# Pre-norm decoder layer: mask and query work moved between engines in batches 0 to 2, pairwise first norm, reordered last copies and end

## What was changed

- First norm: x is loaded as two pairs of batches and one group of four; the statistics and the norm of the first four go pair by pair. IDLE goes from 6 to 5. PE turns column block 0 of the first half, then block 1, with a semaphore and an ACT copy for each, and the W_A products of the first half run block by block.
- Batches: POOL makes the mask bias of batch b + 1 ahead of splitting the context of batch b + 2. In batch 2 the split of the second half's queries leaves the DVE: ACT makes the high part, POOL the low one.
- Last batch: ACT copies the turned rows `x3T` of the first half in front of exps 3 and 4 instead of behind them.
- End: the DVE multiplies hidden blocks 2 and 3 ahead of the last addition to `acc`; PE runs the first two `token_down` of chunk 0 before `turn_sum`; all four `add_sum` stand behind the last `hidden_low`.

```diff
--- before.py
+++ after.py
@@ -77,8 +77,9 @@
 LN3_PARTS = (slice(0, BH), slice(BH, B - 1), slice(B - 1, B))
 OUT_PARTS = (slice(0, 2), slice(2, 4), slice(4, 6), slice(6, 7), slice(7, 8))
 LAG = 2
-IDLE = 6
-NORMS = (0, 2, 6, 8)
+IDLE = 5
+NORMS = (0, 3, 7, 9)
+X_PARTS = (slice(0, 2), slice(2, BH), slice(BH, B))
 
 
 def decoder_layer(nc, x, context, mask, square, ff1, ff2, columns, rows, router, gate, up, down, constants, out):
@@ -228,7 +229,7 @@
         three.close()
 
 
-        in_x = [sem(f"in_x{n}") for n in range(2)]
+        in_x = [sem(f"in_x{n}") for n in range(3)]
         in_lnb, in_consts, in_rows, in_ab, in_oc, in_pq, in_kv, in_router = map(
             sem, ("in_lnb", "in_consts", "in_rows", "in_ab", "in_oc", "in_pq", "in_kv", "in_router"))
         in_ff = [sem(f"in_ff{n}") for n in range(2)]
@@ -242,6 +243,7 @@
         pool_step = sem("pool_step")
 
         turned, turned_out = sem("turned"), sem("turned_out")
+        block_turned, block_copied = sem("block_turned"), sem("block_copied")
         idle_ready = sem("idle_ready")
         ab_done, a_ready, b_ready, h_ready = sem("ab_done"), sem("a_ready"), sem("b_ready"), sem("h_ready")
         z_done, z_ready, bsum_ready, oc_ready, u_ready = sem("z_done"), sem("z_ready"), sem("bsum_ready"), sem("oc_ready"), sem("u_ready")
@@ -263,7 +265,7 @@
         st_done, exp_done, pv_done, oT_out, o_turned, o_step, o_read, o_out = map(
             sem, ("st_done", "exp_done", "pv_done", "oT_out", "o_turned", "o_step", "o_read", "o_out"))
         att_consts, wk_ready, wv_ready, ctx_high, ctx_ready = map(sem, ("att_consts", "wk_ready", "wv_ready", "ctx_high", "ctx_ready"))
-        q_shift, p_added, passed = sem("q_shift"), sem("p_added"), sem("passed")
+        q_shift, q_high, p_added, passed = sem("q_shift"), sem("q_high"), sem("p_added"), sem("passed")
 
         x3_float, x3_turned, x3_high, x3_split, lg_done, soft_exp, lg_ready, cw_ready, cwT_done, cwT_ready = map(
             sem, ("x3_float", "x3_turned", "x3_high", "x3_split", "lg_done", "soft_exp", "lg_ready", "cw_ready", "cwT_done", "cwT_ready"))
@@ -364,10 +366,11 @@
         @block.sync
         def _(sp):
             xv = x.rearrange("s (n b) d -> n s b d", n=2)
-            sp.dma_start(xs[:, 0:BH, :], xv[0]).then_inc(in_x[0], 16)
+            for n in range(2):
+                sp.dma_start(xs[:, 2 * n:2 * n + 2, :], xv[0][:, 2 * n:2 * n + 2, :]).then_inc(in_x[n], 16)
             sp.dma_start(consts[:, :], constants).then_inc(in_consts, 16)
             sp.dma_start(cols[:, :], columns).then_inc(in_consts, 16)
-            sp.dma_start(xs[:, BH:B, :], xv[1]).then_inc(in_x[1], 16)
+            sp.dma_start(xs[:, BH:B, :], xv[1]).then_inc(in_x[2], 16)
             sp.dma_start(wsq[:, W_A:W_B + 1, :, :], square[:, W_A:W_B + 1, :, :]).then_inc(in_ab, 16)
             sp.dma_start(wsq[:, W_O:W_C + 1, :, :], square[:, W_O:W_C + 1, :, :]).then_inc(in_oc, 16)
             sp.dma_start(rowv[:, :, :], rows.rearrange("r d -> (r d)").partition_broadcast(P)
@@ -506,8 +509,8 @@
                 bs = bs or slice(part * BH, (part + 1) * BH)
                 pool.tensor_tensor(rstd[:, ln, bs], var[:, ln, bs], nhalf[:, bs], ALU.pow).then_inc(rstd_ready, 1)
 
-            rsqrt(0, 0)
-            rsqrt(0, 1)
+            for n in range(3):
+                rsqrt(0, n, X_PARTS[n])
             def weight_low(n, c):
 
                 hi, lo = ((w1hi, w1lo), (w2hi, w2lo))[n]
@@ -605,10 +608,10 @@
                     pool.wait_ge(rstd_ready, NORMS[2] + 2)
                     pool.tensor_tensor(shift[:, 2, BH:B], shift[:, 2, BH:B], rstd[:, 2, BH:B], ALU.mult)\
                         .then_inc(q_shift, 1)
+                if b + 1 < B:
+                    mask_bias(b + 1)
                 if b + 2 < B:
                     split_context(b + 2)
-                if b + 1 < B:
-                    mask_bias(b + 1)
                 if b == B - 1:
                     split_low(0, 0)
                 if b:
@@ -618,6 +621,10 @@
                 if b == B - 1:
                     rsqrt(3, 0)
                 weigh_rows(b, 1)
+                if b == 2:
+                    pool.wait_ge(q_high, 1)
+                    pool.tensor_tensor(qlo[:, :, half(1)], qf[1][:, :, half(1)], qhi[:, :, half(1)].bitcast(F32),
+                                       ALU.subtract).then_inc(q_ready, 1)
 
             def split_low(e, n):
 
@@ -754,7 +761,9 @@
                 act.wait_ge(in_ff[n], 16)
                 act.activation((w1hi, w2hi)[n][:, c, :], raw[:, n, c * FF:(c + 1) * FF], ACT.Copy).then_inc(ffw_hi, 1)
 
-            turn_out(0, nT[:, :, half(0)])
+            for k, s, done in ((0, block_turned, block_copied), (1, turned, turned_out)):
+                act.wait_ge(s, 1)
+                act.activation(nT[:, k, half(0)], bank[:, TB[0][k], 0:HALF], ACT.Copy).then_inc(done, 1)
             act.wait_ge(in_consts, 32)
             decay(0, 0)
             decay(0, 1)
@@ -901,18 +910,20 @@
                 max_out(b, 1)
                 if b == 2:
                     query_out(1)
+                    act.wait_ge(q_float, 4)
+                    act.activation(qhi[:, :, half(1)], qf[1][:, :, half(1)], ACT.Copy).then_inc(q_high, 1)
                     key_high(b + 2, 0)
                 if not one_more:
                     split_high(0, 1)
                 if b == 1:
                     ln2(B - 1)
                     turn_out(5, x1T[1][:, 0, :])
+                if not one_more:
+                    turn_out(7, x3T[:, :, half(0)])
                 exps(b, 3)
                 exps(b, 4)
                 if b == 1:
                     turn_out(6, x1T[1][:, 1, :])
-                if not one_more:
-                    turn_out(7, x3T[:, :, half(0)])
                 exps(b, 5)
 
             for b in range(B):
@@ -1073,11 +1084,16 @@
 
 
             dve.memset(hT[:, 0, half(0)], 0.0).then_inc(idle_ready, 1)
-            for h in range(2):
-                dve.wait_ge(in_x[h], 16)
-                statistics(0, h, xs)
-                normalize(0, h, xs, xn)
-                dve.sem_inc(norm_ready, 1)
+            for n in range(2):
+                dve.wait_ge(in_x[n], 16)
+                statistics(0, n, xs, X_PARTS[n])
+            for n in range(2):
+                normalize(0, n, xs, xn, X_PARTS[n])
+            dve.sem_inc(norm_ready, 1)
+            dve.wait_ge(in_x[2], 16)
+            statistics(0, 2, xs, X_PARTS[2])
+            normalize(0, 2, xs, xn, X_PARTS[2])
+            dve.sem_inc(norm_ready, 1)
 
             dve.memset(khl[:, :, :, SK:SK + 1].bitcast(F32), 0.0).then_inc(att_consts, 1)
 
@@ -1302,8 +1318,6 @@
                         sums2(BH + 2 + h // 2)
                     if not b and h == 4:
                         var2()
-                    if b == 2 and h == 2:
-                        split_q(1)
 
             for b in range(B - 1):
                 attend(b)
@@ -1514,11 +1528,11 @@
                 hidden_low(e, n, 0)
                 weigh(e, 0)
                 weigh(e, 1, NF - 2)
-                at(dve, y_out, KB * E)
-                at(dve, acc_done, KB * e + 1)
-                dve.tensor_tensor(acc[:, 1, :], acc[:, 1, :], yw[:, 1, :], ALU.add).then_inc(acc_done, 1)
                 hidden_block(2, e, n)
                 hidden_block(3, e, n)
+                at(dve, y_out, KB * E)
+                at(dve, acc_done, KB * e)
+                dve.tensor_tensor(acc[:, 1, :], acc[:, 1, :], yw[:, 1, :], ALU.add).then_inc(acc_done, 1)
 
             def add_sum(n):
 
@@ -1527,11 +1541,9 @@
                                   xs[:, 2 * n:2 * n + 2, :], ALU.add).then_inc(acc_read, 1)
 
             last_pair()
-            add_sum(0)
-            add_sum(1)
             hidden_low(E - 1, NPAIR - 1, 1)
-            add_sum(2)
-            add_sum(3)
+            for n in range(4):
+                add_sum(n)
             for b in range(B):
                 if b % 2 == 0:
                     dve.wait_ge(token_done, b // 2 + 1)
@@ -1557,12 +1569,27 @@
                 mm(bank[:, 7, 0:HALF], hT[:, 0, 0:P], hT[:, 0, half(0)], start=True, stop=True)
             pe.wait_ge(in_consts, 32)
             pe.wait_ge(norm_ready, 1)
-            turn(0, xn, 0)
+            for k, s in ((0, block_turned), (1, turned)):
+                for b in range(BH):
+                    ins = pe.transpose(bank[:, TB[0][k], b * S:(b + 1) * S], xn[:, b, k * P:(k + 1) * P],
+                                       ident[0:S, 0:S])
+                ins.then_inc(s, 1)
 
             pe.wait_ge(in_ab, 16)
+            for k in range(KB):
+                pe.wait_ge((block_copied, turned_out)[k], 1)
+                for m in range(KB):
+                    ins = mm(bank[:, 2 + m, 0:HALF], wsq[:, W_A, k, m * P:(m + 1) * P], nT[:, k, half(0)],
+                             start=k == 0, stop=k == KB - 1)
+                    if k == KB - 1:
+                        ins.then_inc(ab_done, 1)
+            pe.wait_ge(norm_ready, 2)
```

(16 more changed lines are left out.)

## What the kernel has to compute

```python
def attn(emb):                                   # part 1: a linear recurrence
    a = tanh(emb @ Wa.T + Wa_b); b = emb @ Wb.T + Wb_b; w = emb @ Wo.T + Wo_b
    h = associative_scan(h[t] = a[t] * h[t-1] + b[t])
    z = head_weights * (h @ C.T + C_b + w)
    u = z + layernorm(z, ln_g, ln_b)
    return (u + gelu(u @ f1.T + f1_b) @ f2.T + f2_b) @ p.T + p_b

def xattn(q, ctx, mask):                         # part 2: cross-attention
    scores = heads(q @ Wq.T + bq) . heads(ctx @ Wk.T + bk) / 4
    probs = softmax(where(mask == 0, -inf, scores)); probs = where(isnan(probs), 0, probs)
    return probs @ heads(ctx @ Wv.T + bv)

def ffn(x):                                      # part 3: experts
    cw = softmax(x @ w_router) * softmax(x @ w_gating / 0.1); cw = cw / (sum(cw) + 1e-9)
    h = silu(x @ w_gate[e]) * (x @ w_up[e])
    return sum over e of cw[e] * (h @ w_down[e])

x = x + attn(layernorm(x)); x = x + xattn(layernorm(x), ctx, mask); x = x + ffn(layernorm(x))
```

## The kernel as it stood

| what | before |
|---|---|
| median of 3 runs | 715.11 us (714.73 to 718.47) |
| profiled execution, its own time | 714.92 us |
| its span | 713.1 us |
| PE busy | 693.5 us (97%) |
| weight loads of PE | 607.4 us (85%) |
| DVE busy | 451.4 us (63%) |
| POOL busy | 374.3 us (52%) |
| ACT busy | 310.2 us (43%) |
| waits of PE that name a releaser, in total | 17 us |

### One profiled run, no edit

One profiled execution on the slowest core, in us unless ns is written; L12 is line 12 of the kernel. 1 busy time (PEld: TensorE's weight loads), 2 busy tenths in 40 slices (PEclk: granted clock), 3 DMA queues, 4 the chain that ended last, 5 costly groups with the idle time before them and its releaser, 6 DMA issues.

```text
span 713.1 us, 12339 instructions
## 1 busy us (share of the span) xinstructions
PE 693.5 (97%) x4164; PEld 607.4 (85%) x4164; DVE 451.4 (63%) x891; ACT 310.2 (43%) x506; POOL 374.3 (52%) x414
## 2 busy tenths in 40 slices
PE   8999999999999899999999999999999999999996
PEld 4779876878887689989999999999999999999996
DVE  4764456566567756567657666766666666656756
ACT  2355334644444553434544544453445344544430
POOL 5634335545555626736565565645844835755521
PEclk9999999999999999999999999999999999999999
DMA  8264037636762026202022022020220220210001
GB/s 305 81 219 119 1 98 189 174 112 182 190 176 61 1 70 227 89 1 88 2 88 88 0 89 69 20 88 14 74 88 0 88 88 0 88 56 33 1 1 52
DMA packets 41734, 60.82 MB, mean 85 GB/s; under 512 B 9848, under 2 KB 31224, under 8 KB 41312
## 3 DMA queue, kind: packets, MB, share of 16 engines
q1 hardware_dynamic: 41696, 60.33, 27.6%
HBM read 51.37 MB, written 8.94 MB: 85 GB/s over the span
## 4 chain that ended last, share of the span: by engine, by line
PE 75%; DMA 2%; issue 1%; DVE 1%; ACT 1%; SPq 1%; POOLq 0%; POOL 0%; DVEq 0%; ACTq 0%
PE bank L1602 26%; PE bank L1965 19%; PE bank L1940 17%; PE bank L1735 2%; PE bank L1777 2%; PE bank L1751 2%; PE bank L1918 2%; PE bank L1761 2%; DMA q_dram<-qhl 1%; ACT prob L824 1%; PE bank L2068 0%; PE bank L1646 0%; PE bank L1889 0%; PE bank L1786 0%; DMA k_dram<-khl 0%
## 5 line engine op out<-in xcount | busy, mean ns | idle before, releaser
L682 POOL TENSOR_TENSOR wlo<-raw,whi 128x512 fp32r<-128x512 f32 x28 | 37.9, 1354 | 148.2 <-ACT whi L975 148.2
L997 ACT ACTIVATE hhi<-hidw 128x896 fp32r<-128x896 f32 x56 | 53.1, 949 | 120.0 <-PE bank L1965 113.4
L1602 PE MATMUL bank<-qhl,whi 128*128 128x448 f32 x352 | 100.8, 367 | 0.5 <-DVE qhl L1319 0.5
L1467 DVE TENSOR_TENSOR hlo<-hidw,hhi 128x896 fp32r<-128x896 f32 x56 | 66.4, 1186 | 44.3 <-ACT hhi L997 44.3
L1459 DVE TENSOR_TENSOR hidw<-bank,sg 128x448 f32<-128x448 f32 x112 | 69.4, 622 | 36.9 <-PE bank L1602 36.8
L1450 DVE TENSOR_TENSOR sg<-bank,kept 128x448 f32<-128x448 f32 x112 | 69.2, 618 | 34.9 <-PE bank L1940 34.7
L1229 DVE CUSTOM_DVE_ANT_0 scored<-bank,mbias 112x375 f32<-112x375 f32 x128 | 65.1, 546 | 31.3 <-PE bank L1735 29.4
L1965 PE MATMUL bank<-hhi,wlo 128*128 128x448 f32 x224 | 82.2, 367 | 0.0
L1965 PE MATMUL bank<-hlo,whi 128*128 128x448 f32 x224 | 81.9, 366 | 0.0
L1965 PE MATMUL bank<-hhi,whi 128*128 128x448 f32 x224 | 81.9, 366 | 0.0
L1602 PEld LDWEIGHTS bank<-qhl,whi 128*128 128x128 f32 x352 | 65.5, 188 | 6.9 <-DVE qhl L1319 0.7
(11 more groups left out here) (233 smaller groups left out, 1653.5 us busy)
## 6 DMA issues: line engine op xcount, KB each, us to landing
keys<-k_dram SPq DMA_DIRECT2D x48, 188.0 KB, 3.3
raw<-gate SPq DMA_DIRECT2D x16, 512.0 KB, 4.5
raw<-up SPq DMA_DIRECT2D x16, 512.0 KB, 5.5
raw<-down SPq DMA_DIRECT2D x16, 512.0 KB, 6.2
k_dram<-khl SPq DMA_DIRECT2D x16, 376.0 KB, 2.9
cwb<-cw_dram SPq DMA_DIRECT2D x1, 3584.0 KB, 11.2
qm<-q_dram SPq DMA_DIRECT2D x48, 56.0 KB, 2.5
wsq<-square SPq DMA_DIRECT2D x4, 512.0 KB, 10.5
```

What stands on the lines that cost most here:

```text
L682: pool.tensor_tensor(down_pair(wlo, n), down_raw(n), down_pair(whi, n).bitcast(F32), ALU.subtract).then_inc(d_lo, 1)
L997: act.activation(hhi[:, c, :].rearrange("p (h t) -> p h t", h=2), hidw[:, 2 * c:2 * c + 2, :], ACT.Copy)\
L1467: dve.tensor_tensor(hlo[:, c, :].rearrange("p (h t) -> p h t", h=2), hidw[:, 2 * c:2 * c + 2, :], hhi[:, c, :].bitcast(F32).rearrange("p ( ...
L1602: last = mm(o, w, m, start=i == 0, stop=i == n - 1)
```

## Measured

Run time went down by 0.64%.

| what | before | changed |
|---|---|---|
| median of 5 runs | 715.11 us (714.73 to 718.47) | 711.26 us (711.11 to 711.88) |
| ratio to before | | 0.9936 (95% interval 0.9918 to 0.9954) |
| profiled execution, its own time | 714.92 us | 711.11 us |
| its span | 713.1 us | 709.3 us |

What follows compares the result with a forecast made beforehand. The prediction took TensorE (PE), busy 97% of the span, to bound the kernel. Its terms summed to 4.65 us won, 710.5 us; with 0.5 us for new waits it forecast 711.0 us, range 709.4 to 713.3 us.

Steps and rivals of the forecast that it cites:

- new waits: Whole kernel: some of the summed gain was expected to turn into fresh waits, 0.5 us by estimate.
- Start: Start: turning and copying by blocks 0.7 us after the extra semaphore, norm by pairs 0.4 us; together 1.1 us won.
- TensorE bounds, and waits won add up: Whole kernel: TensorE is busy 97% of the span, so idle time won in separate places should last; sum 4.65 us.
- Mask bias ahead of the context split: Batches 0 and 1: earlier mask bias removes TensorE's waits to turn the maxima, 0.66 and 0.80 us, 1.46 us together.
- The prediction's way to a slower kernel: Six batches: TensorE waits for the later context split in `key(b + 2, 0)`, 7 us lost against 4.65 won, 717.5 us.
- Query split off VectorE: Batch 2: TensorE's 0.85 us wait behind VectorE's query split goes whole; ACT is idle then, so its copy costs nothing.
- Last batch and end: Experts' products stop waiting for `x3T`, 0.45 us; `token_down` products fill the wait before `turn_sum`, 0.8 us of 1.67 us.

## Review

### Why the prediction was right, and where its terms missed

The main cause: the change takes away waits of TensorE in five places, and TensorE is busy 97% of the span, so most of what is won reaches the end. Measured between the same instructions of TensorE in the traces of both kernels, the start won 0.73 us, batches 0 to 2 won 1.09 us, the moved query split 1.41 us, of which 0.77 us was handed back two batches later, the last batch 0.68 us and the end 0.89 us. With 0.01 us between and 0.22 us lost behind the last product that is the 3.80 us of the spans (713.1 to 709.3 us). The prediction had summed 4.65 us, set 0.5 us aside for new waits, and forecast 711.0 us; 711.26 us was measured.

That the total came so near is in part luck. Start and mask order were put 0.37 us too high each, the query split 0.56 us, the last batch 0.23 us and the end 0.09 us too low, so the gross gain was 4.80 us; and what went into new waits and the end was 1.00 us, twice what had been set aside.

**TensorE bounds, and waits won add up: held, but for the 0.77 us handed back.** Three parts put back as before on a second chip each cost time against the changed kernel's 712.02 us there: the mask order 0.56 us (712.58 us; 0.72 us in the trace), the old last copies and the old end together 1.71 us (713.73 us), and the old start, with GpSimd's additions held behind the norm, 0.60 us (712.62 us). The runs of one kernel spread by more than the first and the last of these, so these two rest on the traces.

**Start, 1.1 us forecast, 0.73 us won: mis-sized.** The prediction counted half of the turn and of the copy and an earlier norm. These brought the first product 1.33 us forward, but then the next things in line ended the wait: TensorE stood 0.98 us for the first weights, and the second group of x held VectorE for 0.99 us, for which TensorE waited 0.22 us more. At the first product of z, the next step of part 1, 0.86 us was left. The prediction had no term for the loads that come just behind.

**Mask bias ahead of the context split, 1.46 us forecast: too high.** Both waits went, as argued, but the stretch won 1.09 us, and with the order alone put back it lost 0.72 us. The later context split made TensorE wait 0.39 us once, in batch 1, and 0.22 us fell on a copy of the maxima that another wait had hidden. The rest of the 1.09 us goes with the start: with the old start and the new mask order the same stretch took 44.65 and 44.66 us, against 44.30 us in the changed kernel. The prediction's way to a slower kernel, a context split that holds TensorE in each of six batches for 7 us in all, came about in one batch only.

**Query split off VectorE, 0.85 us forecast: 0.64 us in sum, and wrong in both halves.** The wait of 0.85 us, which the prediction took as the whole, understates: TensorE's next two products, 0.89 us long in the trace of the kernel before, were stretched to the second late pair of maxima, and without the split on VectorE the stretch was 1.41 us shorter. Then a new wait that the prediction had no term for: batch 4's queries are written to DRAM only behind the read of its keys, and that read follows the split of the keys, which moved by only 1.82 us while TensorE had moved by 3.2 us. The wait for the queries grew from 0.34 to 1.11 us. With the queries' write issued ahead of the keys' read that wait was gone, the stretch took 16.97 us instead of 17.89 us (18.15 us on that chip), and the kernel 710.18 us instead of 712.02 us. The split itself had ended 3.6 us earlier (155.1 against 158.7 us); that was of no use as long as the transfer's place in the list stayed.

**Last batch and end, 0.45 and 0.8 us forecast: held in kind, a little low.** They won 0.68 and 0.89 us, and cost 0.69 and 0.97 us when put back on the second chip. In the last batch the earlier copy of the turned rows also took away a second wait, of 0.60 us, which the prediction left out. For the end it had the right limiter: the filling products wait 0.81 us for hidden block 3 to leave its bank.

**Not foreseen: the old kernel's slower executions.** On the second chip the kernel before took 718.24 us and the changed one 712.02 us. Of 19 executions of the kernel before, six had a mean granted clock of 0.999 or more; five of these took 714.88 to 715.80 us, as on the first chip, and one 718.38 us. The other thirteen had a mean clock of 0.994 to 0.997 and took 716.41 to 721.57 us. At half the clock in part of the time, a mean 0.006 below 1 stands for at most 0.006 x 718 = 4.3 us lost, an estimate. It is a bound, because the clock also halves behind the last product, where it costs nothing: on the first chip one execution of the changed kernel had 0.996 and took 711.26 us. No trace of the kernel before was taken on the second chip, so where it lost its time there isn't shown. In profiles of the edited kernels the lower clock stands behind a wait of 1.82 us at the start, of 0.85 us in batch 2, of 1.42 us in batch 4. The Trainium skill, in "TensorE: Matmul & The Clock Gate", section "What's actually happening", has the clock set by how busy the engine has been recently. The rows agree in part: each of these falls stands behind a wait, but with the old mask order a wait of 1.72 us at the start left it at 1.00.

With the old start put back alone, four of six executions took 716.4 us or more, and the profile of one shows VectorE's norm running into GpSimd's additions (4.71 against 1.38 us). With those additions held behind the norm, none of eight took that long. That the slower group hangs on those additions beside the norm is shown by this; how it comes to 4 us is not, as at the first product of z the two profiles differ by only 1.38 us. "SBUF — State Buffer" of the Trainium skill, section "Who interferes with whom", says that the two engines share a pair of ports, which VectorE needs in its two-port modes (open to `tensor_scalar`, the norm's instruction) or with two inputs in SBUF, and that whoever issues first blocks the other. The trace agrees that one is blocked: one norm took 3.32 us against 0.40 us, and ended only behind the third GpSimd instruction in a row.

**Open.** Whether the moved query split is worth anything alone in the times (711.53 us without it, 711.26 and 712.02 us with it); why 0.35 us of batches 0 to 2 go with the start; how the collision at the start leads to the longer wait and the clock's fall in batch 4; and what parts of the 6.2 us on the second chip are clock and what are collisions.

### What to carry to other kernels

Where one engine is busy nearly all the time, sum its waits, but read each one's successor: behind the released wait stands the next transfer or engine, and a transfer queued behind another one in program order does not move when only its data is ready earlier. Compare traces by the distance between the same two instructions, not by busy time. A wait can cost more than its row says: eight products behind the wait of 1.82 us took 4.97 us instead of 3.27 us at the lower clock. So time the old kernel often enough to see its spread (714.88 to 721.57 us in 19 runs here).

### What the runs showed of the hardware that was not expected

- TensorE's granted clock halved, from 2.4 to 1.2 GHz, for some 3 us behind short waits: 0.50 to 0.55 from 12.5 to 16 us, after waits of 0.8 and 1.82 us between which eight small products ran; 0.61 and 0.54 from 159 to 163 us, after one of 0.85 us. It isn't certain: the kernel with the old mask order waited 0.73 and 1.72 us in the place of the first two at a clock of 1.00 throughout.
- Four VectorE instructions took 4.71 us instead of 1.38 us beside GpSimd additions, and in the profiles of the changed kernel these begin only 0.10 us (13.63 against 13.53 us) to 0.66 us after the norm has ended. They start when the row vectors they add have landed, so the landing of that load keeps the two apart.
- A write of the queries to DRAM (448 KB, the second of two issued 0.48 us apart) took 5.59 us, one of the keys (376 KB) 2.46 us. The same write of the queries took 6.22 us in the kernel before and 4.78 us with the query split back on VectorE.
